# A new hand-written order for five engines: odd pass rotations one unit sooner, feed-forward chunks over two rounds, split semaphores for q and k

## The chip, the cores and the metric

The kernel runs on the 8 cores of one Trainium2 chip. Each core takes 2 of the 16 sequences and works alone; nothing is exchanged. The metric is the device time in microseconds (us) of the slowest core.

## The reference

```python
x = causal_attention(layernorm-like prologue) + x      # one small attention, 16-wide q and k
for i in range(6):                                     # DEPTH
    t = shift_tokens(x)                                # half the channels come from the token before
    q, k, v = split(t @ Wqkv[i])                       # 16 heads of 64
    q, k = rotary(l2norm(q) * qs), rotary(l2norm(k) * ks)
    x = local_attention(q, k, v, window 32, look back 1) @ Wo[i] + x
    t = layernorm(shift_tokens(x))
    a, gate = split(t @ W1[i] + b1[i])                 # inner width 341
    x = (a * gelu(gate)) @ W2[i] + b2[i] + x
```

x is (16, 256, 128), float32. A core holds 2 sequences of 256 tokens, in 4 tiles of 128 tokens.

## The kernel before

**Tiling.** A unit is one layer of one tile of 128 tokens: 6 layers by 4 tiles make 24 units (UNITS). A unit has two passes (CPU = 2), each with 8 of the 16 heads; pass n = 2u is the even pass of unit u, pass n = 2u + 1 its odd one. Unit u + 4 is the same tile one layer on and needs the end of unit u.

**Stages of a pass.** TensorE (PE) projects q, k and v (`project`: three 128x512 matmuls each, L352, L353 and L355, with the input split in a high and a low part, of which L355 is the low one). ScalarE (ACT) squares q and k (L900). VectorE (DVE) sums the squares per head (`norms`, L685), multiplies by the cosine and the sine table out of PSUM (`rotate`, L677 and L680) and takes the inverse root of 16 sums by nine tiny dependent steps (`root`: L699, then L575 to L586; in odd passes a 17th column is the layer norm's variance). GpSimd (POOL) adds the two products (`add`, L1048) and multiplies by the root (`norm`, L1060). PE transposes q and k (L378), ACT copies them out, PE makes the scores (mask L391, L397), DVE takes the maximum and subtracts it (L721, L724), ACT the exponent, DVE the sum and reciprocal (L730, L733), POOL scales (L1052), PE transposes the probabilities (L409) and attends (L427).

**End of a unit.** PE multiplies by Wo (`out_projection`, L439), DVE adds x (`add_attention`, L741), PE centres (L450), ACT squares, PE takes the variance (L456), the odd pass's `root` gives the inverse root, PE spreads it (`root_rows`, L462), DVE normalises (L748, L751), PE makes three hidden chunks (`hidden`, L479), ACT does gelu, DVE `gate` (L757), PE multiplies by W2 (`ffn_out`, L489) and DVE adds (`add_ffn`, L766). The next layer of that tile begins with `split_rows` (ACT, and DVE L650).

**Weights.** For the next layer, ACT and POOL split the raw weights in a high and a low part, two chunks a unit in three of every four units (w_hi, and w_lo at L1030); the rotary tables of the next layer are two POOL instructions (L1039) a layer.

**Order.** No scheduler runs: each engine has a program of its own, written out by hand as a loop over passes n, even and odd n having different bodies. A round here is one unit, that is two n. Engines wait for each other by semaphores counting completions; q and k share the counters `rot_mul`, `sq_done`, `added`, `normed`, the three hidden chunks share `w1_done`, `gelu_done`, `gate_done`, and both passes share `root_step` and one scratch `root_t`.

Of the kernel before, what the change touches and what calls it, by code (L numbers as in the profile page):

```python
# [33 lines left out]
HPC = 8  # L34
# [66 lines left out]
def unit_at(m):  # L101

    return m // CPU if m % CPU == 0 and 0 <= m // CPU < UNITS else None


LAST = CPU * (UNITS - 1) + 8


def chunks_at(n):

    layer, at = divmod(n, NT * CPU)
    return [at - 1, at] if layer + 1 < DEPTH and at % 2 and at < CHUNKS else []


def tables_at(n):

    layer, at = divmod(n, NT * CPU)
    return layer + 1 < DEPTH and at == CHUNKS + 1


def out_units(n):

    first = UNITS - NT
    return [w for w in range(first, UNITS) if n == max(CPU * w + 7, CLOCKS + 1)]


def build(nc, a, out):
    with ExitStack() as ctx:
# [32 lines left out]
        root_t = sb("root_t", [128, 2 * HPC + 1])  # L161
# [6 lines left out]
        top = sb("top", [128, 2 * NW])  # L168
# [28 lines left out]
        for r, room in enumerate(rooms):  # L197
# [13 lines left out]
            q_done k_done v_done sq_done rot_mul added ssq_done var_in root_step normed qt_done kt_done  # L211
# [3 lines left out]
            w1_done gelu_done gate_done w2_done x_next fin_tr fin_add""".split()  # L215
        W = type("Sems", (), {n: sem(n) for n in names})
        v_spread = [sem(f"v_spread{k}") for k in range(RING_V)]

# [18 lines left out]
        def _(sp):  # L237
# [29 lines left out]
            for n in range(CLOCKS):  # L267
# [26 lines left out]
        def _(pe):  # L294
# [48 lines left out]
            def project(n, which, dst, done):  # L343

                u, hh = divmod(n, CPU)
                layer = u // NT
                buf, c = layer % 2, hh * 3 + which
                cols = chunk_cols(c)
                wait(pe, W.xs_hi_ready, 2 * (u + 1))
                wait(pe, W.w_lo_ready, CHUNKS * layer + c + 1)  # L350
                xh, xl = xs_hi[:, u % NT, :], xs_lo[:, u % NT, :]
                mm(dst[:], xh, w_lo[:, buf, cols], start=True, stop=False)  # L352
                mm(dst[:], xh, w_hi[:, buf, cols], start=False, stop=False)  # L353
                wait(pe, W.xs_lo_ready, 2 * (u + 1))
                mm(dst[:], xl, w_hi[:, buf, cols], start=False, stop=True).then_inc(done, 1)  # L355

            turns = dict.fromkeys(("q", "p", "k", "v", "o", "hidden", "out"), 0)

            def values_projected(n):
                wait(pe, W.v_out, n)  # L360
                wait(pe, W.gate_done, 3 * turns["hidden"] - 2)
                wait(pe, W.x_next, turns["out"])
                project(n, 2, p_v, W.v_done)
                turns["v"] += 1

            def transposes(n, s):

                wait(pe, W.normed, 2 * n + 1 + s)
# [3 lines left out]
                else:  # L372
                    wait(pe, W.kt_out, n)
                    wait(pe, W.gate_done, 3 * turns["hidden"] - 1)
# [37 lines left out]
            def attend(n):  # L412
# [6 lines left out]
                wait(pe, W.gate_done, 3 * turns["hidden"])  # L419
# [11 lines left out]
            def out_projection(u, hh):  # L431
# [3 lines left out]
                if hh == 0:  # L435
                    wait(pe, W.wo_load, 16 * (layer + 1))
                    wait(pe, W.fn_mul, 2 * u)
# [20 lines left out]
            def root_rows(u):  # L458

                wait(pe, W.root_step, ROOT * (CPU * u + 6))  # L460
                r = root_y[:, (CPU * u + 5) % 2, 2 * HPC:2 * HPC + 1]
                mm(p_f[:, 256:384], r.to_broadcast([128, 128]), ident[:], start=True, stop=True).then_inc(W.rb_done, 1)  # L462

            def hidden(u, c):

                layer, w = u // NT, FCH[c]
                if c == 0:
                    turns["hidden"] += 1
                    wait(pe, W.fn_ready, u + 1)
                    wait(pe, W.ffn_load, 48 * (layer + 1))  # L470
                    wait(pe, W.v_out, turns["v"])
                    wait(pe, W.x_next, turns["out"])
                elif c == 1:
                    wait(pe, W.kt_out, turns["k"])
                else:
                    wait(pe, W.o_out, turns["o"])
# [4 lines left out]
                ins.then_inc(W.w1_done, 1)  # L481

            def ffn_out(u):

                wait(pe, W.v_out, turns["v"])
                turns["out"] += 1
                for k, w in enumerate(FCH):
                    wait(pe, W.gate_done, 3 * u + k + 1)
# [4 lines left out]

            for n in range(LAST):
                live = n < CLOCKS
                if n == 1:
                    first_rows(1)
                if n % CPU == 0:
                    if unit_at(n - 6) is not None:
                        variance(unit_at(n - 6))  # L500
                    if 2 <= n < CLOCKS + 2:
                        transposes(n - 2, 1)
                        values_projected(n - 2)
                    if live:
                        wait(pe, W.rot_mul, 4 * n - 2)
                        if n == 0:
                            pe.wait_ge(W.x_first, 1)
                        project(n, 0, p_q, W.q_done)
                    if 3 <= n < CLOCKS + 3:
                        probs_transposed(n - 3)  # L510
                    if 2 <= n < CLOCKS + 2:
                        scores(n - 2)
                    if live:
                        wait(pe, W.rot_mul, 4 * n)
                        project(n, 1, p_k, W.k_done)
                    if unit_at(n - 6) is not None:
                        root_rows(unit_at(n - 6))
                    if 1 <= n < CLOCKS + 1:
                        values_projected(n - 1)
                    if 3 <= n < CLOCKS + 3:  # L520
                        attend(n - 3)
                    if 1 <= n < CLOCKS + 1:
                        transposes(n - 1, 0)
                    if unit_at(n - 4) is not None:
                        out_projection(unit_at(n - 4), 0)
                    if 1 <= n < CLOCKS + 1:
                        transposes(n - 1, 1)
                    if unit_at(n - 4) is not None:
                        out_projection(unit_at(n - 4), 1)
                    if unit_at(n - 6) is not None:  # L530
                        for c in range(len(FCH)):
                            hidden(unit_at(n - 6), c)
                    if 2 <= n < CLOCKS + 2:
                        probs_transposed(n - 2)
                    if 1 <= n < CLOCKS + 1:
                        scores(n - 1)
                    if unit_at(n - 4) is not None:
                        centred_rows(unit_at(n - 4))
                else:
                    if unit_at(n - 7) is not None:  # L540
                        ffn_out(unit_at(n - 7))
                    if live:
                        wait(pe, W.rot_mul, 4 * n - 2)
                        project(n, 0, p_q, W.q_done)
                        wait(pe, W.rot_mul, 4 * n)
                        project(n, 1, p_k, W.k_done)
                    if 3 <= n < CLOCKS + 3:
                        attend(n - 3)
# [13 lines left out]
        def _(dve):  # L562
# [207 lines left out]
            for n in range(LAST):  # L770
                live = n < CLOCKS
                if n == 2:
                    split_first_rows(1)
# [358 lines left out]
```

## Time and profile before

| | us |
|---|---|
| three runs | 573.33, 574.06, 582.37 |
| median | 574.06 |
| span of the profiled execution, slowest core | 571.0 |
| spans of the 8 cores | 567.6 to 571.0 |
| DVE busy | 510.9 (89%) |
| PE busy | 480.7 (84%) |
| ACT busy | 404.3 (71%) |
| POOL busy | 328.4 (58%) |

The page gives the span of the profiled execution, from the first to the last instruction, and no further time of its own; the median of the runs is 3.1 us above it. Busy shares are averages over the fill at the start, the steady rounds and the drain.

### The profile page before, as it was taken

Reading aid. Unit: us, or ns where it says so; the run is one execution under the profiler, and the core shown is the slowest. Engines: PE = TensorE matmul, PEld = TensorE weight load, DVE = VectorE, ACT = ScalarE, POOL = GpSimd, SP = SyncE. Lnnn points to the kernel's source line nnn. Section 1 sums busy time; section 2 is a strip of 40 time slices with the busy share of each in tenths; the row PEclk is TensorE's granted clock in tenths of the full one; section 3 lists DMA queues with packets and bytes.
Section 4 is the critical chain, followed back from the end, with each engine's and each line's share of the span. In section 5 each row is a group of like instructions: output and inputs, shape, how many; then the busy total and the mean of one; then the engine's idle time right before and its main releaser. Section 6 shows DMA issues by size and latency. Waiting matters only on the chain. (4 is left out here: it accounts for less than half of the span.)

```text
span 571.0 us, 14452 instructions; the slowest of 8 cores (567.6 to 571.0 us)
## 1 busy us (share of the span) xinstructions
PE 480.7 (84%) x5188; PEld 383.4 (67%) x5188; DVE 510.9 (89%) x1267; ACT 404.3 (71%) x788; POOL 328.4 (58%) x298
## 2 busy tenths in 40 slices
PE   0454878898999898998899899899999899989885
PEld 0242566786776786776777678687677677678774
DVE  0569999999999999999999999999999999999754
ACT  1453566788787787797688878679779688787661
POOL 4224766764775755765755666647577565554600
PEclk9965889999998899899899998899899899999897
DMA  7202100016010034010043011062001030001100
GB/s 231 84 1 110 38 28 25 17 39 199 24 39 16 15 93 144 25 40 16 15 140 112 10 39 29 1 188 74 17 22 31 18 94 29 21 18 30 38 11 11
DMA packets 19890, 30.47 MB, mean 53 GB/s; under 512 B 2286, under 2 KB 12524, under 8 KB 19052
## 3 DMA queue, kind: packets, MB, share of 16 engines
q1 hardware_dynamic: 19676, 27.97, 16.0%
q10 hardware_dynamic: 144, 1.57, 0.9%
q8 instruction: 43, 0.70, 0.5%
q14 instruction: 27, 0.22, 0.1%
HBM read 18.26 MB, written 0.26 MB: 32 GB/s over the span
## 5 line engine op out<-in xcount | busy, mean ns | idle before, releaser
L1060 POOL TENSOR_TENSOR rotated<-rotated,root_y 128x512 f32<-128x512 f32 x96 | 99.3, 1045 | 154.4 <-DVE root_y L586 150.9
L1048 POOL TENSOR_TENSOR rotated<-rotated,turned 128x512 f32<-128x512 f32 x96 | 122.4, 1275 | 22.1 <-DVE turned L680 20.9
L930 ACT ACTIVATE probs<-probs 128x512 f32<-128x512 f32 x48 | 30.3, 631 | 74.3 <-DVE probs L724 74.2
L352 PE MATMUL bank<-w_lo,xs_hi 128*128 128x512 f32 x144 | 70.7, 491 | 5.7 <-DVE turned L680 3.9
L378 PE MATMUL bank<-ident,rotated 128*128 128x128 f32 x384 | 63.4, 290 | 9.9 <-POOL rotated L1060 9.2
L355 PE MATMUL bank<-w_hi,xs_lo 128*128 128x512 f32 x144 | 63.3, 440 | 9.2 <-DVE xs_lo L650 9.0
L427 PEld LDWEIGHTS bank<-pt,vring 128*64 128x64 f32 x1536 | 55.4, 147 | 19.2 <-issue 18.9
L834 ACT ACTIVATE qbd<-bank 64x512 f32<-64x512 f32 x96 | 56.7, 590 | 15.2 <-PE bank L378 14.0
L677 DVE TENSOR_TENSOR rotated<-bank,tab 128x512 f32<-128x512 f32 x96 | 65.3, 681 | 0.3 <-issue 0.3
L680 DVE TENSOR_TENSOR turned<-bank,tab 128x512 f32<-128x512 f32 x96 | 65.2, 679 | 0.0
L685 DVE TENSOR_REDUCE ssq<-squares 128x8 f32<-128x512 f32 x96 | 64.2, 668 | 0.0
L427 PE MATMUL bank<-pt,vring 128*64 128x64 f32 x1536 | 62.3, 237 | 0.0
L353 PE MATMUL bank<-w_hi,xs_hi 128*128 128x512 f32 x144 | 62.0, 430 | 0.0
L834 ACT ACTIVATE pt<-bank 64x512 f32<-64x512 f32 x96 | 56.5, 589 | 6.7 <-PE bank L409 5.5
L900 ACT ACTIVATE squares<-bank 128x512 f32<-128x512 f32 x96 | 56.9, 596 | 5.9 <-PE bank L355 4.3
L1052 POOL TENSOR_TENSOR probs<-probs,total 128x512 f32<-128x512 f32 x48 | 50.1, 1043 | 16.9 <-DVE total L733 16.9
L397 PEld LDWEIGHTS bank<-k_t,qbd 128*64 128x64 f32 x1536 | 49.0, 138 | 15.2 <-issue 15.2
L1030 POOL TENSOR_TENSOR w_lo<-raw,w_hi 128x512 fp32r<-128x512 f32 x36 | 45.8, 1296 | 17.9 <-ACT w_hi L834 17.9
L397 PE MATMUL bank<-k_t,qbd 128*64 128x64 f32 (+1 forms) x1536 | 55.6, 226 | 0.0
L378 PEld LDWEIGHTS bank<-ident,rotated 128*128 128x128 f32 x384 | 44.0, 149 | 16.3 <-POOL rotated L1060 14.0
L489 PE MATMUL bank<-hid,w 128*128 128x128 f32 x144 | 32.6, 341 | 22.4 <-DVE hid L757 22.4
L439 PE MATMUL bank<-ot,wo 128*128 128x128 f32 x384 | 50.7, 275 | 0.0
(115 smaller groups left out, 1020.6 us busy)
## 6 DMA issues: line engine op xcount, KB each, us to landing
vring<-vring SPq DMA_DIRECT2D x48, 192.0 KB, 2.5
raw<-in_wqkv SPq DMA_DIRECT2D x5, 1536.0 KB, 9.3
wo<-in_wo SPq DMA_DIRECT2D x6, 512.0 KB, 5.0
w<-in_w SPq DMA_DIRECT2D x6, 341.0 KB
raw<-in_wqkv ACTq DMA_DIRECT2D x1, 1536.0 KB, 10.5
vring<-vring SPq DMA_DIRECT2D x24, 64.0 KB, 2.2
qks<-in_qks SPq DMA_DIRECT2D x6, 128.0 KB, 3.0
w<-in_w SPq DMA_DIRECT2D x6, 128.0 KB
```

The lines of the kernel that those rows point to most:

```text
L352: mm(dst[:], xh, w_lo[:, buf, cols], start=True, stop=False)
L353: mm(dst[:], xh, w_hi[:, buf, cols], start=False, stop=False)
L355: mm(dst[:], xl, w_hi[:, buf, cols], start=False, stop=True).then_inc(done, 1)
L378: ins = transpose(bank[:, 128 * hp:128 * hp + 128], rotated[:, n % 2, s, 128 * hp:128 * hp + 128], ident[:])
L397: ins = mm(p_s[64 * p:64 * p + 64, at + skip:at + 2 * WIN], qbd[:, n % 2, hp, w, :, :].rearrange("p e t -> p (e t)"), k_t[:, slot, hp, WIN ...
L427: ins = mm(o[:, :, j, :], vring[:, n % RING_V, j, 128 * hp + DH * k:128 * hp + DH * k + DH], pt[:, n % 2, 2 * quad + j, p, :, WIN * k:WIN ...
L677: v.tensor_tensor(rotated[:, n % 2, s, :].rearrange("p (h d) -> p h d", h=HPC), src, cos, ALU.mult).then_inc(W.rot_mul, 1)
L680: v.tensor_tensor(turned[:, n % 2, s, :].rearrange("p (h x f) -> p h x f", h=HPC, x=2), swapped, sin, ALU.mult).then_inc(W.rot_mul, 1)
L685: v.tensor_reduce(ssq[:, n % 2, HPC * s:HPC * s + HPC], squares[:, n % 2, s, :].rearrange("p (h d) -> p h d", h=HPC), AX.X, ALU.add).then_ ...
L834: return A(dst, src, ACT.Copy)
L1048: gp.tensor_tensor(x, x, turned[:, n % 2, s, :], ALU.add).then_inc(W.added, 1)
L1060: gp.tensor_tensor(x, x, root_y[:, n % 2, HPC * s:HPC * s + HPC].unsqueeze(2).to_broadcast([128, HPC, DH]), ALU.mult).then_inc(W.normed, 1)
```

## The change

The loops over passes become loops over rounds i; `at(i, lag)` is the unit i - lag, so a lag of 1 works in round i on the unit whose even pass was started in round i - 1. `rotate` is cut in `rotate_cos` and `rotate_sin`, `project` in `project_high` and `project_low`, `softmax_top` in two. In DVE's program, three of the four rotations of the odd pass of unit u now stand at the end of round u and its sums and root at the start of the next. On PE, hidden chunk 0 stands at the end of a round and chunks 1 and 2, with `ffn_out`, in the next. The computation is the same; semaphores are split by q and k, by chunk, and by pass for `root_step`; `root_t` and `top` get two buffers. The four output transposes all stand in one round, after the last unit.

```diff
-        root_t = sb("root_t", [128, 2 * HPC + 1])
+        root_t = sb("root_t", [128, 2, 2 * HPC + 1])
-        top = sb("top", [128, 2 * NW])
+        top = sb("top", [128, 2, 2 * NW])
...
-                    wait(sp, W.w2_done, NT * layer + 1)
+                    wait(sp, W.w2_done, NT * layer)
...
-            def project(n, which, dst, done):
+            def project_high(n, which):
...
+                mm(dst[:], xh, w_lo[:, buf, cols], start=True, stop=False)
+                mm(dst[:], xh, w_hi[:, buf, cols], start=False, stop=False)
+            def project_low(n, which):
...
+                            wait(dve, W.ssq_q, n + 1)
+                            wait(dve, W.ssq_k, n + 1)
...
+FREE_Q = 24
+def out_units(i, lag):
+    k = i - lag
+    return [w for w in range(UNITS - NT, UNITS) if k == max(w + 1, FREE_Q)]
```

In the order fences a row is one instruction or several alike in a row (x2). DVE, the root of an odd pass and what stands around it; before:

```order
L650 TENSOR_TENSOR xs_lo<-X,xs_hi 64x128 x2
L699 TENSOR_SCALAR ssq<-ssq 128x16
L575 TENSOR_SCALAR root_y<-ssq 128x17
L577 TENSOR_TENSOR root_t<-root_y 128x17
L579 SCALAR_TENSOR_TENSOR root_t<-root_t,ssq 128x17
L581 SCALAR_TENSOR_TENSOR root_y<-root_t,root_y 128x17
L677 TENSOR_TENSOR rotated<-bank,tab 128x512
L680 TENSOR_TENSOR turned<-bank,tab 128x512
L577 TENSOR_TENSOR root_t<-root_y 128x17
L583 TENSOR_TENSOR root_t<-root_t,ssq 128x17
L585 SCALAR_TENSOR_TENSOR root_t<-root_t 128x17
L586 SCALAR_TENSOR_TENSOR root_y<-root_t,root_y 128x17
```

and after, where L702 is the sine product, L690 the cosine, L707 the sums, L724 and L592 to L603 the root, L667 the split:

```order
L702 TENSOR_TENSOR turned<-bank,tab 128x512 x2
L690 TENSOR_TENSOR rotated<-bank,tab 128x512
L707 TENSOR_REDUCE ssq<-squares 128x8 x2
L740 TENSOR_SCALAR ssq<-bank 128x1
L724 TENSOR_SCALAR ssq<-ssq 128x16
L592 TENSOR_SCALAR root_y<-ssq 128x17
L594 TENSOR_TENSOR root_t<-root_y 128x17
L596 SCALAR_TENSOR_TENSOR root_t<-root_t,ssq 128x17
L598 SCALAR_TENSOR_TENSOR root_y<-root_t,root_y 128x17
L594 TENSOR_TENSOR root_t<-root_y 128x17
L600 TENSOR_TENSOR root_t<-root_t,ssq 128x17
L602 SCALAR_TENSOR_TENSOR root_t<-root_t 128x17
```

The rotations no longer stand between the steps of the root but ahead of the sums, and the split (L667) and the last cosine product (L690) have moved behind it.

DVE, the root of an even pass, before (L741 adds the attention, L757 is a gate, L721 the maximum):

```order
L699 TENSOR_SCALAR ssq<-ssq 128x16
L741 TENSOR_TENSOR Y<-bank,X 128x128
L575 TENSOR_SCALAR root_y<-ssq 128x16
L677 TENSOR_TENSOR rotated<-bank,tab 128x512
L680 TENSOR_TENSOR turned<-bank,tab 128x512
L757 SCALAR_TENSOR_TENSOR hid<-bank,vecs,hid 128x128
L577 TENSOR_TENSOR root_t<-root_y 128x16
L579 SCALAR_TENSOR_TENSOR root_t<-root_t,ssq 128x16
L581 SCALAR_TENSOR_TENSOR root_y<-root_t,root_y 128x16
L757 SCALAR_TENSOR_TENSOR hid<-bank,vecs,hid 128x128
L577 TENSOR_TENSOR root_t<-root_y 128x16
```

and after (L760 and L763 are the softmax's sum and reciprocal, L747 and L754 the maximum and the subtraction of the odd pass):

```order
L724 TENSOR_SCALAR ssq<-ssq 128x16
L760 TENSOR_REDUCE total<-probs 128x8
L763 RECIPROCAL total<-total 128x8
L747 TENSOR_REDUCE top<-bank 128x8
L754 TENSOR_TENSOR probs<-bank,top 128x512
L592 TENSOR_SCALAR root_y<-ssq 128x16
L594 TENSOR_TENSOR root_t<-root_y 128x16
L596 SCALAR_TENSOR_TENSOR root_t<-root_t,ssq 128x16
L598 SCALAR_TENSOR_TENSOR root_y<-root_t,root_y 128x16
L594 TENSOR_TENSOR root_t<-root_y 128x16
```

The odd pass's softmax stands between the first and the second step, and the rest of the root in one piece behind it.

PE, around the scores of the odd pass, before:

```order
L479 MATMUL bank<-f_n,w 128x128 x4
L479 MATMUL bank<-f_n,w 85x128 x2
L409 MATMUL bank<-ident,probs 128x128 x4
L391 MATMUL bank<-wmask,ident_b 128x512
L397 MATMUL bank<-k_t,qbd 64x64 x16
L450 MATMUL bank<-Y,centre 128x128 x2
L489 MATMUL bank<-hid,w 128x128 x3
L352 MATMUL bank<-w_lo,xs_hi 128x512
```

and after (L406 scores, L365, L366 and L372 the projections, L490 hidden chunks, L448 Wo, L418 transposed probabilities, L459 centring, L501 W2):

```order
L406 MATMUL bank<-k_t,qbd 64x64 x16
L365 MATMUL bank<-w_lo,xs_hi 128x512
L366 MATMUL bank<-w_hi,xs_hi 128x512
L490 MATMUL bank<-f_n,w 128x128 x2
L490 MATMUL bank<-f_n,w 85x128 x2
L365 MATMUL bank<-w_lo,xs_hi 128x512
L366 MATMUL bank<-w_hi,xs_hi 128x512
L372 MATMUL bank<-w_hi,xs_lo 128x512
L448 MATMUL bank<-ot,wo 128x128 x4
L372 MATMUL bank<-w_hi,xs_lo 128x512
L418 MATMUL bank<-ident,probs 128x128 x4
L459 MATMUL bank<-Y,centre 128x128 x2
```

Between the scores and the W2 product (which follows the last row) now stand both projections of the next odd pass, half of Wo and two hidden chunks.

## Rows read from the trace of the kernel before

**Rows 1.** The page: busy time of the engines; granted TensorE clock in 40 slices.

```profile
PE 480.7 (84%) x5188; PEld 383.4 (67%) x5188; DVE 510.9 (89%) x1267; ACT 404.3 (71%) x788; POOL 328.4 (58%) x298
PEclk9965889999998899899899998899899899999897
```

**Rows 2.** Timeline of POOL (start, length, [idle before]): one such row a round, two left out.

```profile
301.73 2.04 POOL L1060 TENSOR_TENSOR rotated<-rotated,root_y 128x512 f32<-128x512 f32 x2 [3.09 <-DVE root_y L586]
...
365.17 2.04 POOL L1060 TENSOR_TENSOR rotated<-rotated,root_y 128x512 f32<-128x512 f32 x2 [2.67 <-DVE root_y L586]
```

**Rows 3.** Timeline of DVE in the round from 301 to 322 us.

```profile
304.95 1.53 DVE L650 TENSOR_TENSOR xs_lo<-X,xs_hi 64x128 fp32r<-64x128 f32 x2
...
307.15 0.18 DVE L579 SCALAR_TENSOR_TENSOR root_t<-root_t,ssq 128x17 f32<-128x17 f32 x1
307.36 0.18 DVE L581 SCALAR_TENSOR_TENSOR root_y<-root_t,root_y 128x17 f32<-128x17 f32 x1
...
311.08 0.83 DVE L751 TENSOR_SCALAR f_n<-f_n,vecs 128x128 f32<-128x128 f32 x1
...
315.84 1.11 DVE L575 TENSOR_SCALAR root_y<-ssq 128x16 int32<-128x16 int32 x1
316.87 0.68 DVE L677 TENSOR_TENSOR rotated<-bank,tab 128x512 f32<-128x512 f32 x1
317.47 0.67 DVE L680 TENSOR_TENSOR turned<-bank,tab 128x512 f32<-128x512 f32 x1
...
318.32 1.19 DVE L577 TENSOR_TENSOR root_t<-root_y 128x16 f32<-128x16 f32 x1
```

**Rows 4.** Timeline of POOL in the same round.

```profile
304.73 1.29 POOL L1048 TENSOR_TENSOR rotated<-rotated,turned 128x512 f32<-128x512 f32 x1
...
310.54 1.28 POOL L1048 TENSOR_TENSOR rotated<-rotated,turned 128x512 f32<-128x512 f32 x1
311.97 1.05 POOL L1060 TENSOR_TENSOR rotated<-rotated,root_y 128x512 f32<-128x512 f32 x1
...
314.42 2.50 POOL L1030 TENSOR_TENSOR w_lo<-raw,w_hi 128x512 fp32r<-128x512 f32 x2
316.87 2.61 POOL L1048 TENSOR_TENSOR rotated<-rotated,turned 128x512 f32<-128x512 f32 x2
```

**Rows 5.** Timeline of PE: the slot of a step is the next row's start less its own.

```profile
302.82 0.66 PE L378 MATMUL bank<-ident,rotated 128*128 128x128 f32 x4
...
320.83 0.48 PE L352 MATMUL bank<-w_lo,xs_hi 128*128 128x512 f32 x1
...
321.62 0.40 PE L352 MATMUL bank<-w_lo,xs_hi 128*128 128x512 f32 x1
...
333.09 1.06 PE L439 MATMUL bank<-ot,wo 128*128 128x128 f32 x8
333.98 0.60 PE L378 MATMUL bank<-ident,rotated 128*128 128x128 f32 x4
...
335.31 1.49 PE L479 MATMUL bank<-f_n,w 128*128 128x128 f32 x12
...
337.08 0.38 PE L391 MATMUL bank<-wmask,ident_b 128*128 128x512 bf16 x1
...
338.47 1.03 PE L450 MATMUL bank<-Y,centre 64*128 64x128 f32 x4
339.43 0.49 PE L489 MATMUL bank<-hid,w 128*128 128x128 f32 x2
...
557.80 0.93 PE L489 MATMUL bank<-hid,w 128*128 128x128 f32 x6
```

**Rows 6.** Timeline of PE: scores of pass 7 and of pass 47.

```profile
107.07 0.38 PE L391 MATMUL bank<-wmask,ident_b 128*128 128x512 bf16 x1
...
544.29 0.38 PE L391 MATMUL bank<-wmask,ident_b 128*128 128x512 bf16 x1
```

**Rows 7.** Windows, PE: stretch, length, busy (records), granted clock, DMA.

```profile
175.00:180.00 5.00, 5.00 (x48) 0.67 0.01 3
```

More of the change, by code:

```diff
@@ L98, in spread_count, with at, next_chunks, next_tables @@
     return (32 if (n // CPU) % TPB else 16) * (n // RING_V + 1)
[L101 to L124, printed above, removed]
+def at(i, lag, more=0):
+    return [i - lag] if 0 <= i - lag < UNITS + more else []
+def next_chunks(u):
+    layer, k = divmod(u, NT)
+    return [2 * k, 2 * k + 1] if layer + 1 < DEPTH and 2 * k < CHUNKS else []
+def next_tables(u):
+    layer, k = divmod(u, NT)
+    return layer + 1 < DEPTH and k == CHUNKS // 2
+FREE_Q = 24
+def out_units(i, lag):
+    k = i - lag
+    return [w for w in range(UNITS - NT, UNITS) if k == max(w + 1, FREE_Q)]
 def build(nc, a, out):
@@ L341, in _ @@
             pe.wait_ge(W.mload, 16 * 4)
-            def project(n, which, dst, done):
+            turns = dict.fromkeys(("q", "p", "k", "v", "o", "hidden", "hidden_1", "hidden_2", "out"), 0)
+            def project_high(n, which):
                 u, hh = divmod(n, CPU)
@@ L491, in ffn_out @@
                 ins.then_inc(W.w2_done, 1)
[L494 to L548, printed above, removed]
-                    if 1 <= n < CLOCKS + 1:
-                        transposes(n - 1, 0)
-                for w in out_units(n):
-                    _, b, t = where(w)
-                    k = w % NT
-                    wait(pe, W.x_next, w + 1)
-                    if k == 0:
-                        wait(pe, W.rot_mul, 4 * CLOCKS)
-                    wait(pe, W.fin_add, k)
-                    transpose(p_q[:, 128 * k:128 * k + 128], X[:, b, 1 + TILE * t:1 + TILE * t + TILE], ident[:]
-                              ).then_inc(W.fin_tr, 1)
@@ L958, in gelu @@
                 w = FCH[c]
[L959 removed]
+                wait(act, w1_done[c], u + 1)
                 wait(act, W.w2_done, u)
                 A(hid[0:w, c, :], p_hid[c][0:w, TILE:2 * TILE], ACT.Gelu,
[L962 to L967 removed]
+                  bias=vecs[0:w, u // NT, V_GATE + c:V_GATE + c + 1]).then_inc(gelu_done[c], 1)
@@ new lines, in split_next_weights, with later_tables @@
+            def split_next_weights(u):
+                for c in next_chunks(u):
+                    split_weights(u // NT + 1, c)
+            def later_tables(u):
+                if next_tables(u):
+                    tables(u // NT + 1)
+            for i in range(UNITS + 5):
+                for u in at(i, 2):
+                    scale(CPU * u + 1)
+                for u in at(i, 1):
+                    norm(CPU * u, 1)
+                    add(CPU * u + 1, 0)
+                    norm(CPU * u + 1, 0)
+                    add(CPU * u + 1, 1)
+                    later_tables(u)
+                    norm(CPU * u + 1, 1)
+                    split_next_weights(u)
+                for u in at(i, 0):
+                    add(CPU * u, 0)
+                for u in at(i, 1):
+                    scale(CPU * u)
+                for u in at(i, 0):
+                    norm(CPU * u, 0)
+                    add(CPU * u, 1)
```

455 lines of the change are left out of this document (263 added, 192 removed).

## The prediction

> **What bounds the kernel now.** I read the busy shares first [rows 1], where DVE leads with 89%, but that is a mean over fill and drain. The timeline of POOL shows one pair of `norm` instructions a round; from 301.73 to 365.17 three rounds pass, 21.1 us each [rows 2]. The scores of passes 7 and 47 are 21 rounds apart: 437.2 us, 20.8 a round [rows 6]. Inside a round DVE's rows follow each other without a hole: DVE bounds every steady round.
>
> But not all of that time is DVE's own work. The same tiny root step lasts 0.18 us at 307.15 and 307.36, and 1.11 at 315.84 and 1.19 at 318.32 [rows 3]. POOL's timeline explains them [rows 4]: the w_lo pair ends at 314.42 + 2.50 = 316.92, the step at 315.84 ends at 316.95; the pair of adds ends at 319.48, the step of 318.32 at 319.51. The bias of L751 at 311.08 ends at 311.91, POOL's add at 311.82. So a DVE instruction with all operands in SBUF ends only after the POOL instruction it meets; those that read PSUM (L677, L680: 0.68) do not care. This costs DVE about 0.93 + 1.0 + 0.6 on these three and 1.0 on the split L650 (1.53 for two, from 304.95, with POOL busy to 306.02), 3.5 us a round. The Trainium skill (SBUF — State Buffer, SBUF: two separate sides) says that DVE and GpSimd have one shared port pair, an exclusive lock held for a whole instruction, taken also by a DVE instruction with two SBUF inputs; the trace agrees with it at 318.32.
>
> **The change part by part.** *No instruction is added or removed in a steady round.* The sum of DVE's own slots stays near 20.8 - 3.5 = 17.3 us; contiguous root steps lose the overlap with neighbours (0.21 from 307.15 to 307.36 each, against 0.09 where another instruction stood next), some 0.2 to 0.5. If only DVE counted, the round would be 17.5 plus what collisions are left. The split semaphores and second buffers cost no instruction; I put them at nothing, hidden under the 0.60 slots of DVE (316.87 to 317.47).
>
> *The collisions.* After an even root POOL runs `norm` (1.0), `add` (1.3), `scale` (1.0) and `norm` (1.0), 4.4 us; then it waits for the last cosine product of the odd pass (L690), which stands behind the odd root and the split. The odd root begins 5.6 us after the even one ends: DVE meets no POOL there. The even root (all but its first step) meets at most the tail of a `scale`. The bias meets one `add`: up to 1.1. So 3.5 shrinks to about 1.3.
>
> *What is late next.* I followed a round of the new order by hand, slots from rows. PE, from the start of the odd scores, its time 0: scores 1.39 (337.08 to 338.47), two projections 2 x 0.79, two hidden chunks 0.88 (2/3 of 335.31 to 337.08 less 0.44 for four transposes), half of Wo 0.89, transposes 0.44, centring 0.96, W2 0.93 and 0.04 to the release [rows 5]: `add_ffn` starts at **7.1**. Its own predecessors on DVE are ready at 6.6, so PE decides. Then DVE: `add_ffn` 0.27, five large ones (three rotations, two sums) 3.00, the tail of the sums 0.11, nine root steps 1.80, the split 0.45, the cosine 0.68 [rows 3]: **6.3**. Then POOL: release 0.09, `add` to `norm` 1.43 (310.54 to 311.97) [rows 4], `norm` to the transposes 1.09 (301.73 to 302.82) [rows 2, 5]: **2.6**. Then PE: transposes 0.50, the low projection 0.24, attention 1.19 (an estimate from the neighbours: the slots between 320.83 and 333.09 leave 1.13 to 1.26), half of Wo 0.89 (333.09 to 333.98), transposes 0.60, ACT's copy 0.60 and hand-overs 0.10: **4.1**, and the next odd scores start. Sum 7.12 + 6.31 + 2.61 + 4.12 = **20.16 us**. This ring passes PE, DVE, POOL, PE, ACT, and none of its members is busy all the time; DVE alone needs 19.7 counted the same way (it also waits about 1 us for the even scores).
>
> Even units add 0.17, as ACT copies keys in two pieces. In the table round, five times, the tables (two of POOL's) stand between `add` and `norm` of the odd k: POOL is 1.4 later, 0.8 of it past PE's slack: 21.0. The w_lo pair stands after the `norm` the ring needs and costs nothing in it.
>
> *The rounds.* From pass 7's scores to pass 47's: five table rounds 105; twelve rounds with weights, 60.8 by three, 243; three of the last layer 61; the last, without split and new projections, 19.5. Together 428.5 against 437.2: **-8.7**.
>
> *Fill.* Followed the same way: PE now transposes the second sequence's rows before q of pass 0, and the first root, in one piece, is 1.4 later; the earlier odd rotations give it back, and pass 7's scores start at about 106.2 against 107.07 [rows 6]: **-0.9** (bounds -3 and +2). *Drain.* The last unit's `add_ffn` comes 24 us after pass 47's scores in both; but the four output transposes and additions, three of which had stood between earlier work, now follow the last unit: three at 0.77, **+2.3**.
>
> *Clock.* In stretches of low clock PE gets less done (granted 0.67 from 175 to 180 us, a mean of its two levels, 1.2 and 2.4 GHz [rows 7]; the dips of the slices in rows 1). Before, DVE covered that. Now 11 us of each ring are PE's. Its longest waits in the new round are 0.9 us, against 1.1 and more before, so dips should be rarer; I take **+3**, two or three dips of 5 us at two thirds of the work (bounds 0 and +12, one in every second round).
>
> *Raw weights.* They are asked for after v of the last pass of a layer and needed some 14 us later, about as long as they take to be issued and land; a late landing holds ACT's copies of q, whose slack to the ring is 0.9: nothing, at most 1 us a layer.
>
> Sum: 571.0 - 8.7 - 0.9 + 2.3 + 3 = 566.7 span; with the 3.1 between span and median 569.8, said as 570, of 574.06.
>
> **The rivals.** *A: the ring is looser than I count.* If POOL's `norm` and the transposes were ready in time (PE waits 0.87 there by my count), DVE's 19.7 would bind: 0.65 a round, 21 rounds, -14: 556. For it: several slots are rounded up, and before the change no engine but DVE was ever late. Against: every item of the ring is a measured slot.
>
> *B: slower, by collisions.* DVE has 0.5 us to spare before `add_ffn`. By my count the w_lo pair ends 0.15 us before the first step of the even root begins, and `scale` at its second. If POOL comes 1 us later there, DVE waits for up to two POOL instructions more, 2.2 us; past the 0.5 that is 1.7 a round, and if the whole root falls among POOL's instructions, a step may cost 1.0 to 1.3 each instead of 0.21. In the 15 rounds with weights 1.7 makes +26: 596; half of it 583. It decides where POOL's order slips by more than the 0.5. For it: 0.15 us is no margin. Against: POOL has nothing after `scale` until the root ends, so the loss is bounded.
>
> *C: slower by the clock.* One dip in every round on PE's 11 us: a third of 5 us lost, half of it on the ring, 0.8 a round: +17, 587. For it: PE is now bound and waits in four places. Against: its waits are shorter. The Trainium skill (TensorE: Matmul & The Clock Gate, HAM oscillation — how this bites in real kernels) describes waits that send the array to half rate again and again; by it, four short waits a round would make this case likelier than I hold it.
>
> *D: nothing comes of it.* DVE stays bound with as many collisions elsewhere, 574.
>
> **How the numbers follow.** The ring as walked 45% (570, with its bounds 563 to 577); A 25% (556 to 561); B 13% (577 to 592); C 7% (580 to 590); D 10% (572 to 577). A kernel of this kind can be told from no change at 2%, 562.6 and 585.5. Faster by more: A nearly whole and a little of the ring, 0.27. Slower: half of B and half of C, rounded up, 0.13. The rest is within. The range runs from 555 to 584, which leaves out the lower end of A and the upper ends of B and C.
>
> **What would show it.** In the profile after: rounds of 20.2 to 20.3 us, the table round 21; DVE's steps of the odd root at 0.18 and no longer 1.1; DVE waiting in front of `add_ffn` for PE's W2 and in front of the even maximum for the scores, together 1 to 2 us a round; PE waiting 0.5 for the sum of `add_ffn` and 0.9 for `norm` of the odd q; DVE's busy time down by some 50 us in all. Wrong would be: DVE still without holes (A or D), root steps of 1 us (B), PE records at half rate in each round (C).

## The result, and the profile after

The changed kernel takes 578.8 us (median of 4 runs, 577.7 to 579.3) against 574.0: ratio 1.0083, 95% interval 1.0068 to 1.0099. It is slower by 0.8% where 0.7% faster was forecast, inside the range but on the other side of the kernel before. The span of its profiled execution is 577.2 us against 571.0. In the profile of experiment 10 cores 0 to 3 ran at a lower granted clock (0.84 to 0.87) than cores 4 to 7 (0.93 to 0.94), so its rounds are read on core 5.

The page of the changed kernel, busy time of the engines and granted clock, answers to [rows 1]:

```profile
PE 477.2 (83%) x5188; PEld 383.2 (66%) x5188; DVE 459.4 (80%) x1240; ACT 409.7 (71%) x788; POOL 327.5 (57%) x298
PEclk9999899999999999999999999999999999999987
```

DVE lost 51.5 us of busy time, as forecast, and in the rounds the clock dips of the kernel before are gone; yet nothing was won. Rows of DVE in one round, others left out (`...`), among them the second to eighth step of the odd root (line numbers are those of the changed kernel):

```profile
319.34 0.16 DVE L592 TENSOR_SCALAR root_y<-ssq 128x16 int32<-128x16 int32 x1
319.54 0.18 DVE L594 TENSOR_TENSOR root_t<-root_y 128x16 f32<-128x16 f32 x1
...
323.62 0.35 DVE L801 SCALAR_TENSOR_TENSOR X<-bank,vecs,Y 128x128 f32<-128x128 f32 x1 [0.60 <-PE bank L501]
323.89 1.28 DVE L702 TENSOR_TENSOR turned<-bank,tab 128x512 f32<-128x512 f32 x2
...
325.68 1.27 DVE L707 TENSOR_REDUCE ssq<-squares 128x8 f32<-128x512 f32 x2
327.04 0.16 DVE L740 TENSOR_SCALAR ssq<-bank 128x1 f32<-128x1 f32 x1
327.15 0.18 DVE L724 TENSOR_SCALAR ssq<-ssq 128x16 f32<-128x16 f32 x1
...
328.86 0.18 DVE L603 SCALAR_TENSOR_TENSOR root_y<-root_t,root_y 128x17 f32<-128x17 f32 x1
328.95 0.60 DVE L667 TENSOR_TENSOR xs_lo<-X,xs_hi 64x128 fp32r<-64x128 f32 x2
329.58 0.69 DVE L690 TENSOR_TENSOR rotated<-bank,tab 128x512 f32<-128x512 f32 x1
330.95 0.69 DVE L747 TENSOR_REDUCE top<-bank 128x8 f32<-128x512 f32 x1 [0.68 <-PE bank L406]
```

No root step is stretched (0.16 and 0.18 at 319.34 and 319.54, where [rows 3] have 1.11 and 1.19). In place of the stretches stand waits for PE: 0.60 before `add_ffn` (L801), 0.68 before the even maximum (L747). PE and POOL in the same round:

```profile
316.50 0.38 PE L400 MATMUL bank<-wmask,ident_b 128*128 128x512 bf16 x1 [0.46 <-issue]
...
322.65 0.94 PE L501 MATMUL bank<-hid,w 128*128 128x128 f32 x6
324.18 0.48 PE L365 MATMUL bank<-w_lo,xs_hi 128*128 128x512 f32 x1 [0.59 <-issue]
...
324.96 0.60 PE L387 MATMUL bank<-ident,rotated 128*128 128x128 f32 x4
325.49 1.20 PE L436 MATMUL bank<-pt,vring 128*64 128x64 f32 x32
326.62 0.38 PE L465 MATMUL bank<-mean,f_sq 128*128 128x1 f32 x2
...
332.88 0.66 PE L387 MATMUL bank<-ident,rotated 128*128 128x128 f32 x4 [0.86 <-POOL rotated L1110]
...
334.82 1.16 PE L448 MATMUL bank<-ot,wo 128*128 128x128 f32 x8
335.82 0.60 PE L387 MATMUL bank<-ident,rotated 128*128 128x128 f32 x4
...
337.15 0.38 PE L400 MATMUL bank<-wmask,ident_b 128*128 128x512 bf16 x1 [0.29 <-issue]
```

```profile
330.35 1.28 POOL L1098 TENSOR_TENSOR rotated<-rotated,turned 128x512 f32<-128x512 f32 x1 [5.03 <-DVE rotated L690]
331.77 1.05 POOL L1110 TENSOR_TENSOR rotated<-rotated,root_y 128x512 f32<-128x512 f32 x1
```

The ring can be read off: odd scores 316.50, `add_ffn` 323.62, end of the cosine product 330.27, transposes of the odd q 332.88, next odd scores 337.15. Its legs are 7.12, 6.65, 2.61 and 4.27, together 20.65; forecast were 7.12, 6.31, 2.61 and 4.12. Even units take 20.82, table rounds 21.36 to 21.48.

The scores that open and close the 21 rounds, in the changed kernel (the one at 107.07 in [rows 6], which the prediction calls that of pass 7, is that of pass 5; the count of 21 rounds is right):

```profile
106.95 0.38 PE L400 MATMUL bank<-wmask,ident_b 128*128 128x512 bf16 x1 [0.46 <-issue]
...
545.25 0.38 PE L400 MATMUL bank<-wmask,ident_b 128*128 128x512 bf16 x1 [0.29 <-issue]
```

So the 21 rounds take 438.3 us against 437.2 before and 428.5 forecast. Behind them the last `add_ffn` comes 27.1 us later (572.33) against 23.7 before (567.97), and the outputs add 1.8.

### The profile page after: what moved, and what is told of

Its sections match the earlier page's. It is cut to its first block and busy times, and to the rows that moved or that the text cites. A ratio compares the mean times of both kernels' runs of the same rounds, so it can differ in the third digit from the quotient of the medians.

```text
span 577.2 us, 14664 instructions; the slowest of 8 cores (573.2 to 577.2 us)
## 1 busy us (share of the span) xinstructions
PE 477.2 (83%) x5188; PEld 383.2 (66%) x5188; DVE 459.4 (80%) x1240; ACT 409.7 (71%) x788; POOL 327.5 (57%) x298
## 5 line engine op out<-in xcount | busy, mean ns | idle before, releaser
L365 PE MATMUL bank<-w_lo,xs_hi 128*128 128x512 f32 x144 | 69.6, 483 | 16.6 <-issue 12.6
L387 PE MATMUL bank<-ident,rotated 128*128 128x128 f32 x384 | 60.2, 280 | 23.6 <-POOL rotated L1110 22.9
L946 ACT ACTIVATE squares<-bank 128x512 f32<-128x512 f32 x96 | 54.5, 594 | 32.8 <-PE bank L372 32.8
L702 DVE TENSOR_TENSOR turned<-bank,tab 128x512 f32<-128x512 f32 x96 | 61.5, 679 | 7.2 <-POOL tab L1089 4.9
L690 DVE TENSOR_TENSOR rotated<-bank,tab 128x512 f32<-128x512 f32 x96 | 65.3, 680 | 0.6
L372 PE MATMUL bank<-w_hi,xs_lo 128*128 128x512 f32 x144 | 64.5, 451 | 0.0
L707 DVE TENSOR_REDUCE ssq<-squares 128x8 f32<-128x512 f32 x96 | 62.7, 674 | 0.0
L878 ACT ACTIVATE k_t<-bank 128x128 f32<-128x128 f32 (+1 forms) x72 | 32.7, 489 | 40.3 <-PE bank L387 40.3
L366 PE MATMUL bank<-w_hi,xs_hi 128*128 128x512 f32 x144 | 58.9, 409 | 0.0
L436 PE MATMUL bank<-pt,vring 128*64 128x64 f32 x1536 | 58.2, 228 | 0.3 <-ACT pt L878 0.3
L436 PEld LDWEIGHTS bank<-pt,vring 128*64 128x64 f32 x1536 | 51.5, 138 | 10.0 <-issue 9.4
L406 PEld LDWEIGHTS bank<-k_t,qbd 128*64 128x64 f32 x1536 | 49.4, 139 | 11.7 <-issue 11.7
L406 PE MATMUL bank<-k_t,qbd 128*64 128x64 f32 (+1 forms) x1536 | 56.1, 227 | 0.0
L448 PE MATMUL bank<-ot,wo 128*128 128x128 f32 x384 | 54.0, 284 | 0.0
L448 PEld LDWEIGHTS bank<-ot,wo 128*128 128x128 f32 x384 | 49.0, 194 | 3.6
```

The source lines that it names most:

```text
L372: mm((p_q, p_k, p_v)[which][:], xs_lo[:, u % NT, :], w_hi[:, u // NT % 2, chunk_cols(hh * 3 + which)], start=False, stop=True).then_inc((W ...
L387: ins = transpose(bank[:, 128 * hp:128 * hp + 128], rotated[:, n % 2, s, 128 * hp:128 * hp + 128], ident[:])
L406: ins = mm(p_s[64 * p:64 * p + 64, at + skip:at + 2 * WIN], qbd[:, n % 2, hp, w, :, :].rearrange("p e t -> p (e t)"), k_t[:, slot, hp, WIN ...
L436: ins = mm(o[:, :, j, :], vring[:, n % RING_V, j, 128 * hp + DH * k:128 * hp + DH * k + DH], pt[:, n % 2, 2 * quad + j, p, :, WIN * k:WIN ...
L448: ins = mm(p_f[:, 0:TILE], wo[:, layer % 2, PAIRS * hh + k, :], ot[:, (CPU * u + hh) % RING_V, k, :], start=(hh == 0 and k == 0), stop=(hh ...
L690: v.tensor_tensor(rotated[:, n % 2, s, :].rearrange("p (h d) -> p h d", h=HPC), src, cos, ALU.mult).then_inc((W.rot_q, W.rot_k)[s], 1)
```

## Experiments

Each ratio is to the kernel before; the changed kernel stands at 1.008. "A round" is the distance of two `add_ffn`.

**1. The split of the rows taken out of the ring.** DVE and PE:

```diff
+                for u in at(i, 1):
+                    rotate_cos(CPU * u + 1, 0)
                 for u in at(i, 0):
                     split_later_rows(u)
                 for u in at(i, 1):
-                    rotate_cos(CPU * u + 1, 0)
                     softmax_top(CPU * u)
 # PE
+                for u in at(i, 3):
+                    root_rows(u)
                 for u in at(i, 0):
+                    project_high(CPU * u, 0)
                     project_low(CPU * u, 1)
                     if u == 0:
                         first_rows(1)
-                for u in at(i, 3):
-                    root_rows(u)
-                for u in at(i, 0):
-                    project_high(CPU * u, 0)
```

> The changed kernel with DVE's split of the rows (L667, 0.60 us a round) moved from before the cosine product of the odd q to behind it, and PE's last product of the even k moved behind the projection of the even q, so that the later split is not waited for. No instruction added or removed. Theory R (a ring PE, DVE, POOL, PE, ACT of 20.65 us a round sets the pace, and the split is a member of it): POOL's add comes 0.6 us earlier in each of 20 rounds, the round is 20.05, the time 579 - 12 = 567, ratio to the kernel before 0.988. Theory S (the sum of DVE's instructions and collisions sets the pace): the same instructions in DVE, so no change, 579, ratio 1.008; more if the split now meets POOL's add. Theory C (the drain and the clock lose the time, not the rounds): 579.

Measured: 567.2 us, ratio 0.9875 (0.9852 to 0.9899); rounds of 20.05 and 20.20, -0.61 each, as theory R has it. The same instructions in another place take 2% less time than the changed kernel: S and C are out. How much of it belongs to the PE product that was moved along with the split is not told apart. One of the 21 rounds took 23.18; ACT's row there shows why, the raw weights of the next layer landed late:

```profile
220.45 1.15 ACT L878 ACTIVATE w_hi<-raw 128x512 fp32r<-128x512 f32 x2 [2.82 <-DMA raw<-in_wqkv]
```

**2. and 3. The same instruction on the ring and off it.**

```diff
+            def probe(u):
+                wait(dve, W.probed, u)
+                v.tensor_reduce(spare[:], x_tok[:, 0:4, :], AX.X, ALU.add).then_inc(W.probed, 1)
...
 # experiment 2, at the end of the round
                     rotate_cos(CPU * u + 1, 1)
+                    probe(u)
...
 # experiment 3
                     rotate_cos(CPU * u + 1, 0)
+                    probe(u)
                     softmax_top(CPU * u)
```

> The changed kernel with one more DVE instruction a round, a sum over 512 elements of a constant tile (0.6 us, result unused), behind the rotations of the odd pass, which is on the ring of theory R. R: each of 24 rounds 0.6 longer, 579 + 14 = 593, ratio 1.033. Theory S (DVE's own sum sets the pace): the same 593.

> The same additional DVE instruction as in the probe on the ring, but in front of the maximum of the even scores, where DVE waits 0.68 us for PE. R: nothing of the 0.6 is seen, at most the part in which it meets POOL's add: 579 to 583, ratio 1.008 to 1.016. S: the same 593 as on the ring, ratio 1.033.

Measured: on the ring 589.5 us, ratio 1.0265 (1.0237 to 1.0293), rounds of 21.15 and 21.31, +0.49; off it 577.9, ratio 1.0067 (1.0042 to 1.0092), rounds of 20.65 and 20.83 as without it. So 0.6 us of DVE cost 0.49 or nothing, by place alone. That 0.49 and not 0.60 was seen fits experiment 6: behind the place of the probe DVE already had a short wait, 0.16, for PE's variance, which the probe fills.

**4. The tables behind the norm.**

```diff
-                    later_tables(u)
                     norm(CPU * u + 1, 1)
+                    later_tables(u)
```

> The changed kernel with POOL's two table instructions (1.4 us together, five times) moved behind the norm of the odd k. R: the five table rounds of 21.45 fall to the 20.65 of their neighbours, -4.0, 575, ratio 1.001. S and C: no change, ratio 1.008.

Measured: 591.8 us, ratio 1.0298 (1.0269 to 1.0326). A miss. Between the scores of passes 5 and 7 stand 20.65 us, as R has it; but the next such round takes 25.06 (23.8, 24.5, 22.3 and 25.5 in the other layers). DVE's waits at the first layer change name the first cause:

```profile
126.29 1.29 DVE L702 TENSOR_TENSOR turned<-bank,tab 128x512 f32<-128x512 f32 x2 [1.92 <-POOL tab L1089]
...
136.25 0.35 DVE L801 SCALAR_TENSOR_TENSOR X<-bank,vecs,Y 128x128 f32<-128x128 f32 x1 [1.22 <-PE bank L501]
...
141.57 0.16 DVE L740 TENSOR_SCALAR ssq<-bank 128x1 f32<-128x1 f32 x1 [1.99 <-PE bank L465]
```

The even rotation of the new layer waits for the tables, in the changed kernel too:

```profile
125.95 1.29 DVE L702 TENSOR_TENSOR turned<-bank,tab 128x512 f32<-128x512 f32 x2 [0.73 <-POOL tab L1089]
```

Of the 0.73 nothing reaches the round of the changed kernel: there `add_ffn` follows the odd scores by 7.12 (135.48 less 128.36), as in the other rounds. The 1.9 does: with the late `norm` gone the scores come earlier than DVE can follow. Behind this longer wait PE stood still for 1.04 us before centring, and its clock fell. Windows of that run (stretch, length, busy time by engine, granted clock, DMA):

```profile
126.00:134.00 8.00, 6.52 (x66) 5.05 (x64) 7.40 (x22) 7.29 (x12) 3.23 (x4) 1.00 0.96 312
134.00:141.00 7.00, 6.38 (x47) 5.16 (x47) 4.32 (x9) 3.65 (x9) 3.57 (x4) 0.52 0.09 27
141.00:150.00 9.00, 7.86 (x100) 6.18 (x97) 6.96 (x20) 5.54 (x12) 4.82 (x5) 1.00 0.13 42
```

Seven us at 0.52, about the lower level of 1.2 GHz. From centring to the variance product PE needs 7.67 us here (133.48 to 141.15) and 4.93 in the changed kernel (321.69 to 326.62): the dip costs 2.7 us of ring, and the wait ahead of it 1.04. This is rival C's mechanism, which the rounds of the changed kernel do not show.

**5. The tables before the add instead,** where POOL waits 5.0 us:

```diff
                     norm(CPU * u, 1)
+                    later_tables(u)
                     add(CPU * u + 1, 0)
                     norm(CPU * u + 1, 0)
                     add(CPU * u + 1, 1)
-                    later_tables(u)
                     norm(CPU * u + 1, 1)
```

> The changed kernel with POOL's two table instructions moved forward, from before the norm of the odd k to before the add of the odd q, where POOL waits 5.0 us for DVE. Theory R (the ring) with T (the table round of 21.40 is long because POOL delivers norm late and DVE waits 1.0 us for the tables): both go, the two sums of DVE (L707) may meet the tables for 0.4 us, so table rounds of 20.7 to 21.1, five times, time 576 to 577, ratio 1.003 to 1.005. Theory K (a moved table shifts PE's waits and the clock falls to its lower level in the next round, as it did with the tables behind the norm): some rounds of 23 and more, ratio above 1.015.

Measured: 575.3 us, ratio 1.0017 (0.9999 to 1.0035); all table rounds 20.64 to 20.66 (one of 20.74), -0.75 each, and no dip. No meeting with the sums is seen.

**6. The sine rotation before `add_ffn`, alone and with the variance.** Alone:

```diff
+                for u in at(i, 0):
+                    rotate_sin(CPU * u + 1, 0)
                 for u in at(i, 3):
                     add_ffn(u)
                 for u in at(i, 0):
-                    rotate_sin(CPU * u + 1, 0)
```

> The changed kernel with DVE's first rotation of the odd pass (L702, q, 0.60 us) moved from behind add_ffn to before it, where DVE waits 0.60 us for PE's W2. No instruction added. Theory R (ring): the leg from add_ffn to the cosine product is 0.6 shorter, add_ffn itself as early as before; PE's own leg from add_ffn to the transposes of the odd q leaves 0.86 of room, so rounds of 20.05 and 20.20, -0.6 times 22, 566, ratio 0.986. Theory S (DVE's sum): no change, 1.008. A wait on another engine in its place (the squares of the odd q late): less than -0.6 a round.

Measured: 578.6 us, ratio 1.0063 (1.0038 to 1.0089), rounds of 20.65 and 20.83, no change. A miss of my reading of the ring. DVE's row says what came in its place:

```profile
323.36 0.35 DVE L801 SCALAR_TENSOR_TENSOR X<-bank,vecs,Y 128x128 f32<-128x128 f32 x1
...
326.78 0.16 DVE L740 TENSOR_SCALAR ssq<-bank 128x1 f32<-128x1 f32 x1 [0.69 <-PE bank L465]
```

A second way leads from `add_ffn` to the odd root: v (PE waits there for `add_ffn`, which frees its bank), transposes, attention, variance product, 3.42 us, where DVE's own way was 3.27. So besides the sine the variance was moved:

```diff
                     project_low(CPU * u, 2)
+                for u in at(i, 3):
+                    variance(u)
                 for u in at(i, 1):
                     transposes(CPU * u, 0)
                 for u in at(i, 2):
                     attend(CPU * u)
-                for u in at(i, 3):
-                    variance(u)
 # ACT: ffn_squares(u) ahead of split_later_rows(u)
```

> The order with the sine rotation of the odd q before add_ffn, and besides ahead of attention of the even pass: PE's variance product (L465; with ACT's squares for it ahead of the split of the rows). Theory V: the sine moved alone brought nothing because a second path leads from add_ffn to the odd root, over PE (projection of v, which waits for add_ffn, transposes, attention, variance: add_ffn at 323.36, variance product at 326.36, DVE 0.69 us in wait for it); with the product some 1.7 us earlier the 0.6 of the sine and the 0.16 of the old wait are won: rounds of 19.9 to 20.1, time 562 to 564, ratio 0.981. Theory S (DVE's sum) or another path of the same length behind it: no change, ratio 1.007.

Measured: 564.2 us, ratio 0.9807 (0.9770 to 0.9845), rounds of 19.95 and 20.12, -0.70, but for one of 23.75, in which ACT waited 3.03 for raw weights. Theory V holds.

**7. The third feed-forward chunk back before the odd scores.**

```diff
                     hidden(u, 0)
+                    hidden(u, 2)
                 for u in at(i, 1):
                     scores(CPU * u + 1)
 # at(i, 4), the round after
                     hidden(u, 1)
-                    hidden(u, 2)
```

> The changed kernel with the third feed-forward chunk (hidden 2, 0.44 us on PE) moved from behind the odd scores to before them, where PE waits 0.3 to 0.46 us for ACT's copy of the keys. Theory R: the odd scores start 0.1 later, the leg from them to add_ffn is 0.44 shorter, so 0.3 a round less, 20.35 and 20.5, time 573, ratio 0.998. If the chunks' split over two rounds had no part in the ring, or DVE's chain of the odd softmax is late next: no change, 1.008.

Measured: 570.0 us, ratio 0.9930 (0.9908 to 0.9952), rounds of 20.22 and 20.38, -0.43. The place was right and the size was not (0.3 forecast): the products of the scores (L406) start 1.64 behind the start of the transposes with the chunk (329.33 to 330.97) as without it (335.82 to 337.46), so its whole 0.44 is hidden behind ACT's copy of the keys. Of the three chunks the change moved two, and this one costs 1.5% where it went.

**8. and 9. The end of the kernel.** First outputs as they come and the last Wo and centring early:

```diff
-FREE_Q = 24
+FREE_Q = 0
 # PE, u = UNITS - 1 only
                     out_projection(u, 0)
+                    out_projection(u, 1)
 # centred_rows(u) then ahead of hidden(u - 1, 1)
 # DVE: the additions to the output one round later
-                for w in out_units(i, 3):
+                for w in out_units(i, 4):
```

> The changed kernel with another order behind the last pass alone: the output transposes and additions each as soon as its unit is done and one other is behind it, instead of all four behind the last; the second half of Wo of the last unit directly behind the first, and its centring ahead of the hidden chunks of the unit before. Rounds as in the changed kernel (20.66, 20.82, 21.40). Theory E (the end costs 2.3 by the outputs and 3.4 by the order and the clock in the last unit): -2.3 and some -1.5 of the 3.4, time 575, ratio 1.002. Theory F (the end costs nothing of it, the last unit's own chain is as long in both): -2.3 at the outputs alone, 576.5, ratio 1.004.

Measured: 577.9 us, ratio 1.0057 (1.0040 to 1.0074), 1 us less. From the last scores to the last `add_ffn` it still takes 27.6; only outputs were won (two finishes instead of four behind it).

Then the order of the last exponent:

```diff
+                if i == UNITS:
+                    exponents(CPU * (i - 1) + 1)
                 for u in at(i, 3):
                     gelu(u, 0)
 # DVE: softmax_total of that pass ahead of gate; PE: ffn_out ahead of it behind probs_transposed
```

> The changed kernel with the order of the last units alone changed: ACT takes the exponents of pass 47 ahead of the three gelus of the unit before (which need another function table, 2 x 1.28 us of loading around them), DVE its sum ahead of the gates, PE the W2 of that unit behind the transposed probabilities. Rounds as in the changed kernel. Theory E (of the 3.4 us that the end is longer than before, 1.0 comes from that exponent standing behind the gelus, and PE's wait of 1.5 us behind it brings the lower clock): attention of pass 47 starts 1 to 2 us earlier and at the higher clock, -1.5 to -3, 576 to 577, ratio 1.003. Theory F: the end is bound elsewhere, no change, 1.008.

Measured: 584.6 us, ratio 1.0161 (1.0123 to 1.0198), a miss: the exponent came 1.4 us earlier (548.07 for 549.50), but PE now waited 2.08 for `pt`, and the clock was low from there on to about 565. Windows of PE in this run, then in the changed kernel, then in the kernel before:

```profile
551.00:558.00 7.00, 4.79 (x44) 0.52 0.00 0
558.00:565.00 7.00, 5.90 (x49) 0.51 0.00 0
```

```profile
551.00:554.80 3.80, 2.01 (x38) 1.00 0.00 0
554.80:558.80 4.00, 3.98 (x42) 0.60 0.00 0
```

```profile
549.00:553.00 4.00, 2.09 (x28) 1.00 0.11 33
553.00:559.00 6.00, 5.68 (x59) 1.00 0.01 3
```

So the clock is one part of the 3.4 us by which the changed kernel's end is longer: behind a wait of 1.53 attention of pass 47 takes 1.77 at 0.60 against 1.20 before, eight products of Wo 2.08 against 16 in 2.05. An estimate from these rows, with 1.06 for eight products at the higher clock (560.25), is 0.6 + 1.0 = 1.6 us. Another part is that POOL's `scale` of pass 47 comes 1.0 later after the scores (5.91 against 4.87). How the rest is shared out between order and clock no run here settles, as both repairs were met by a lower clock.

**10. and 11. What bounded the kernel before.** The probe in that kernel, behind the rotation of the even k, and in another run in front of the odd root:

```diff
 # experiment 10
                     if live:
                         rotate(n, 1)
+                        probe(n // CPU)
...
 # experiment 11
+                    if live and n > 0:
+                        probe(n // CPU - 1)
                     if n > 0:
                         root(n - 1, 0, 5)
```

> The kernel before with the same additional DVE instruction a round as in the two probes (0.6 us, sum over a constant tile), behind the cosine product of the even pass. Theory B (DVE bounds every round of the kernel before, there is no place in which it waits): 0.6 a round, 24 rounds, +14, 588, ratio 1.025; with a meeting of POOL's instruction up to 1.04. If not DVE but a ring bounds it too: less than half of that.

> The kernel before with the additional DVE instruction (0.60 us) in front of the odd root, where POOL stands idle and no DVE instruction is stretched by one of POOL's. In front of a stretched step the same instruction cost nothing (the step fell from 1.19 to 0.61 us). Theory P (a round of the kernel before is a ring as well: DVE's odd root, POOL's norm, add, norm, scale, w_lo pair and two adds, the stretched step of the even root, and round again; DVE is without a hole only because the stretched instructions fill its waits): 0.6 a round, 21.44 in the rounds with weights, 574 + 14 = 588, ratio 1.024. Theory Q (neither DVE nor POOL bounds it, and the holes close up again): below 0.3 a round, ratio below 1.012.

Measured: behind the rotation of the even k 573.9 us, ratio 0.9992 (0.9966 to 1.0017): nothing, against theory B; rounds of 20.83 and 20.84 with weights and 20.05 to 20.08 without, all as without the probe. In front of the odd root 587.6, ratio 1.0231 (1.0211 to 1.0250), rounds of 21.42 for 20.84: the full 0.59. Rows of DVE and POOL of the first of the two show where the 0.6 went:

```profile
321.59 0.67 DVE L765 TENSOR_REDUCE spare<-x_tok 128x4 f32<-128x512 f32 x1
...
322.44 0.61 DVE L578 TENSOR_TENSOR root_t<-root_y 128x16 f32<-128x16 f32 x1
...
320.40 2.62 POOL L1055 TENSOR_TENSOR rotated<-rotated,turned 128x512 f32<-128x512 f32 x2
```

The root step that [rows 3] show with 1.19 is down to 0.61. It ends with POOL's pair of adds either way (323.05 and 323.02 here), so 0.6 us more in front of it costs nothing. The kernel before ran in a ring too: odd root on DVE, then POOL without a break but for 0.40, from this `norm` to the end of the adds [rows 4], then the even root.

```profile
309.54 1.05 POOL L1060 TENSOR_TENSOR rotated<-rotated,root_y 128x512 f32<-128x512 f32 x1 [3.52 <-DVE root_y L586]
...
313.42 1.04 POOL L1052 TENSOR_TENSOR probs<-probs,total 128x512 f32<-128x512 f32 x1 [0.40 <-DVE total L733]
```

**12. All moves together,** without the last exponent.

> All moves together: split of the rows behind the cosine, even projection ahead of the low product, sine before add_ffn, variance early, third chunk before the odd scores, tables between norm and add, outputs as they come. No instruction added. Theory R: the ring's legs are 6.68 + 5.26 + 2.61 + 4.27 = 18.8, PE's own way from add_ffn to the transposes of the odd q makes 19.1 of it, and DVE's instructions alone 19.0: rounds of 19.1 to 19.5, 540 to 550, ratio 0.95. If the clock falls now or collisions of DVE with POOL take the room: rounds over 20, above 560, ratio above 0.975.

Measured: 551.3 us, ratio 0.9613 (0.9560 to 0.9666); rounds between 19.17 and 19.71, but for the first two, 20.74 and 21.33 (in the second ACT waits 1.94 for raw weights); 1 us above the upper end of what R gave. Better than both kernels, by 4% and 5%.

```profile
PE 457.5 (83%) x5141; PEld 383.9 (70%) x5188; DVE 461.7 (84%) x1240; ACT 406.8 (74%) x788; POOL 328.3 (60%) x298
```

DVE is as busy as in the changed kernel (461.7 against 459.4), which takes 27 us longer: its busy time did not set the time there. Here it nearly does. In the round of 19.17 the one wait that its rows mark is

```profile
318.74 0.69 DVE L754 TENSOR_REDUCE top<-bank 128x8 f32<-128x512 f32 x1 [0.41 <-PE bank L406]
```

so a further cut of the ring alone would soon meet DVE's own sum.

## Why the prediction was wrong

**DVE bounds every steady round: failed, by experiments 10 and 11.** DVE's rows had no hole because the stretched instructions are waits drawn as work. The Trainium skill (Perfetto Trace Analysis, Identifying the Most-Contended Engine) takes the engine with the highest occupancy for the bottleneck; here the measurement decides otherwise: at 89% DVE took 0.6 us more a round for nothing in one place and paid it in full in another. The mechanism of the stretch itself was right: moved away from POOL's instructions the same steps take 0.16 to 0.18, and 51.5 us of busy time went (some 50 forecast). It was put too widely, as holding for every DVE instruction with all operands in SBUF: in the trace before a sum over SBUF (L730) runs at its usual length with POOL's `norm` pair of [rows 2] beside it, 301.73 to 303.77:

```profile
301.71 0.69 DVE L730 TENSOR_REDUCE total<-probs 128x8 f32<-128x512 f32 x1
```

The forecast does not hang on that.

**The ring: the mechanism right, its size 0.49 a round too small.** Experiments 1, 2 and 7 show that its members set the time nearly one for one, experiment 3 that 0.6 us of DVE beside it costs nothing. The mis-sized terms of 20.16 us: the split 0.63, not 0.45; the wait for PE's variance, 0.16, a second way from `add_ffn` that the walk left out (experiment 6); PE's last leg 4.27, not 4.12, of which half of Wo is 1.00, not 0.89. With 20.65 and the +0.16 of even units (0.17 forecast) the 15 plain rounds cost 7.5 us more than forecast. The five table rounds, 21.4 for 21.0, cost 2.0 more by the same fault: what the tables add was sized right, 0.75 (experiment 5) for 0.8. The last round cost 0.3: 9.8 of the 21 rounds in all. **This is the step that turned the sign**: a gain of 8.7 us out of 437 hung on 0.4 us a round, and 0.49 was missing.

**Fill:** scores at 106.95, not 106.2: +0.8. **Drain:** "the last unit's `add_ffn` comes 24 us after pass 47's scores in both" failed, 23.7 and 27.1, +3.4; a lower clock is one part, some 1.6 by the estimate in experiment 9, and experiments 8 and 9 leave the rest open. **Outputs:** +1.8 for +2.3. **Clock:** +3 forecast for the rounds, none came: granted 1.00 in every stretch from 107 to 545 us. Sum of the misses: 9.8 + 0.8 + 3.4 - 0.5 - 3 = 10.5, the 577.2 of the span against 566.7. The median lies 1.6 above the span instead of 3.1, hence 9.0 between 569.8 and 578.8.

**Rivals.** A (looser ring, 556): no, the ring was longer than counted, not shorter. Its 19.7 for DVE alone was too much as well, as experiment 12 has rounds of 19.2. B (collisions at the even root): its 577 to 592 holds the time, but that is chance, as the steps of the even root take 0.16 to 0.18. C: not in the rounds of the changed kernel. PE waits there 0.59, 0.46, 0.86 and 0.30 us a round and keeps 1.00. The Trainium skill (TensorE: Matmul & The Clock Gate, HAM oscillation — how this bites in real kernels) tells of long waits, of 3 to 5 us in its case, that send the array down again and again; the prediction leaned on it for short ones, and short ones here did not do it. Yet experiments 4 and 9 show that waits well under 3 us can be followed by a dip: 1.04 and 2.08 us. D (nothing comes of it, 574): 5 us too low, and wrong in its reason, as the collisions it counts on are gone.

**Raw weights,** put at nothing or 1 us a layer: in the changed kernel ACT does not wait for them; with shorter rounds they cost ACT 2.8 us in one layer of five in experiment 1 and 3.0 in experiment 6.

## What to carry to other kernels

Before an engine without holes is called the bound, look whether some of its instructions are stretched; the shortest test is one more instruction of known length, once in front of a stretched one and once elsewhere. When work is moved between engines that wait for each other, follow the ring of waits and each second way that joins it, and trust a gain only if it is larger than the sum of the roundings of its terms: here 0.4 us of 21 decided, with some 15 terms. A ring that is known is also worth using: the moves of experiment 12, without a new instruction, gave 5%.

## What the runs showed of the hardware beyond that

A sum (TENSOR_REDUCE) over SBUF on DVE is not stretched where a root step is: in experiment 10 the probe at 321.59 took 0.67 us with POOL's adds running (320.40 to 323.02), as where POOL stood idle (0.69 at 312.85 in experiment 11), and the step behind it ended with POOL. The Trainium skill (SBUF — State Buffer, SBUF: two separate sides) lets a DVE instruction with two SBUF inputs, or in a two-port mode, contend with POOL; the sum, with one input, agrees with that, and so does the stretched step with its two. The step at 315.84 in [rows 3] has one input and is stretched as well; whether it runs in such a mode no run here tells.

In experiment 4 the granted clock was 0.52 with PE busy 6.38 of 7 us in that very stretch. It fell behind a wait of 1.04 us, at the end of a stretch with the DMA engines 96% busy; the same load of weights in the changed kernel brought no dip (1.00 from 122 to 143 us), so the load alone did not make one. In the kernel before a wait of 1.07 us in the last unit (ahead of the PE row at 551.99) brought none either (1.00 from 549 to 559): the length of one wait does not decide it.
